# Regrouping the row-maximum chunks of causal attention: 384 and 128 columns of one head share a bank

**Profile.** The page is one execution under the profiler, slowest core; times in us unless marked ns, Lnnn a source line. Parts: engine busy times, 40 slices in busy tenths (PEclk is TensorE's granted clock), DMA queues, the critical chain, the costliest instruction groups (busy, mean ns, idle before and its releaser), DMA issues.

```text
span 2649.1 us, 60031 instructions
## 1 busy us (share of the span) xinstructions
PE 2375.5 (90%) x18363; PEld 1325.4 (50%) x18363; DVE 1810.4 (68%) x7946; ACT 1688.1 (64%) x2796; POOL 1780.6 (67%) x2141
## 2 busy tenths in 40 slices
PE   2899999999989878999999999988999999999888
PEld 1344444444448764544444545444444444444687
DVE  4788888888833247767667767767888888887222
ACT  2477777777755435555556555646777777777544
POOL 7679898989546554444445445556889898884565
PEclk9999999999989889999999999999999999999899
DMA  2343433434227684665655646423344343432576
GB/s 78 89 100 94 100 97 89 104 78 107 66 98 243 210 199 98 131 121 110 130 120 118 132 100 133 109 53 79 81 97 93 89 105 79 109 83 54 176 241 194
DMA packets 232049, 303.81 MB, mean 115 GB/s; under 512 B 26020, under 2 KB 194410, under 8 KB 222512
## 3 DMA queue, kind: packets, MB, share of 16 engines
q1 hardware_dynamic: 218752, 269.58, 43.4%
q0 software_dynamic: 12544, 29.47, 3.3%
q10 hardware_dynamic: 432, 0.92, 0.1%
HBM read 216.16 MB, written 86.86 MB: 114 GB/s over the span
## 4 chain that ended last, share of the span: by engine, by line
PE 58%; issue 10%; DVE 9%; ACT 6%; DMA 6%; SPq 5%; POOL 4%; DVEq 0%; POOLq 0%; ACTq 0%
PE ps_pv L1266 13%; PE ps_max L1244 12%; PE ps_scores L1226 10%; DVE masked L1522 6%; PE ps_mix L1139 5%; PE ps_mix L1145 4%; DMA qstack<-mT 4%; PE ps_scores L1324 4%; PE ps_scores L1314 4%; PE ps_scores L1229 3%; ACT probs L907 3%; PE ps_mix L1135 3%; SPq L543 2%; SPq L528 1%; ACT rot L932 1%
## 5 line engine op out<-in xcount | busy, mean ns | idle before, releaser
L1522 DVE CUSTOM_DVE_ANT_0 masked<-ps_max,con 128x512 bf16<-128x512 f32 (+3 forms) x3072 | 1394.8, 487 | 471.9 <-PE ps_max L1244 447.6
L907 ACT ACTIVATE probs<-ps_scores 128x1024 f32<-128x1024 f32 x960 | 972.0, 1019 | 409.0 <-PE ps_scores L1229 237.4
L1244 PE MATMUL ps_max<-kstack,qstack 112*128 112x512 bf16 (+3 forms) x3072 | 770.6, 306 | 76.0 <-DVE mx L1522 69.3
L699 POOL TENSOR_SCALAR_AFFINE_SELECT probs<-probs 128x512 f32<-128x512 f32 x768 | 477.8, 637 | 407.4 <-ACT probs L907 405.6
L1226 PE MATMUL ps_scores<-qstack,kstack 113*128 113x512 bf16 (+3 forms) x3072 | 672.4, 301 | 59.1 <-ACT probs L907 42.5
L1266 PE MATMUL ps_pv<-probs,vones 128*18 128x512 f32 (+3 forms) x6144 | 530.8, 441 | 11.3 <-POOL probs L699 11.3
L1244 PEld LDWEIGHTS ps_max<-kstack,qstack 112*128 112x128 bf16 x3072 | 259.0, 99 | 540.4 <-DVE mx L1522 394.7
L1226 PEld LDWEIGHTS ps_scores<-qstack,kstack 113*128 113x128 bf16 x3072 | 280.6, 98 | 211.6 <-ACT probs L907 43.5
L1229 PE MATMUL ps_scores<-qrope,krope 128*128 128x512 bf16 (+3 forms) x1024 | 271.7, 300 | 0.0
L1522 DVE DVE_READ_ACCUMULATOR2_ANT mx<- 128x1 f32 x3072 | 252.9, 82 | 0.0
L1266 PEld LDWEIGHTS ps_pv<-probs,vones 128*18 128x18 f32 x6144 | 123.5, 97 | 240.3 <-issue 199.6
(11 more groups left out here) (156 smaller groups left out, 3013.1 us busy)
## 6 DMA issues: line engine op xcount, KB each, us to landing
probs<-wexp_dram SPq DMA_DIRECT2D x76, 578.0 KB, 4.9
kstack<-k_dram SPq DMA_DIRECT2D x576, 64.0 KB
tok<-sorted_dram SPq DMA_DIRECT2D x76, 257.0 KB
q_dram<-qparts SPq DMA_DIRECT2D x48, 384.0 KB, 2.7
k_dram<-kparts SPq DMA_DIRECT2D x48, 384.0 KB, 2.6
qstack<-q_dram SPq DMA_DIRECT2D x96, 192.0 KB
qstack<-r_dram SPq DMA_DIRECT2D x64, 256.0 KB
kstack<-r_dram SPq DMA_DIRECT2D x64, 256.0 KB
```

The source lines that it names most:

```text
L699: last = pool.affine_select(out=v, in_=v, compare_op=ALU.is_ge, fill=0.0, base=0, pattern=[[0, 4], [1, P]], channel_multiplier=-1)
L907: act.activation(probs[quad % 2][:, piece, :], ps_scores[c % 2][:, :], ACT.Exp, scale=s["scale"])\
L1244: last = pe.matmul(ps[:, k * width:(k + 1) * width], qstack[par][0:s["krows"], h + k, i * P:(i + 1) * P], kstack[par][0:s["krows"], h + k, ...
L1522: last = dve.tensor_tensor_reduce(masked[n % 2][:, k * width:(k + 1) * width], ps_max[n % 2][:, k * width:(k + 1) * width], const("mask")[ ...
```

**Starting point.**

| | before |
|---|---|
| median of 3 runs | 2645.27 us (2642.64 to 2650.47) |
| profiled execution | 2650.8 us, its span 2649.1 us |
| TensorE (PE) busy | 2375.5 us, 90% |
| TensorE weight load (PEld) busy | 1325.4 us, 50% |
| VectorE (DVE) busy | 1810.4 us, 68% |
| ScalarE (ACT) busy | 1688.1 us, 64% |
| GpSimd (POOL) busy | 1780.6 us, 67% |

**Task.**

```python
scores = jnp.einsum('bhqd,bhkd->bhqk', q, k) / np.sqrt(HEAD_DIM)
causal = jnp.tril(jnp.ones((t, t), dtype=bool))
scores = jnp.where(causal, scores, -jnp.inf)
attn = jax.nn.softmax(scores, axis=-1)
out = jnp.einsum('bhqk,bhkd->bhqd', attn, v)
```

**Change tried.** A half of eight heads had 22 chunks: eight with one block of 512, eight with one block of 384, four with two blocks of 256, and two with four blocks of 128, in this order. It now has 20 chunks: eight with one block of 512, eight with a 384 block and the 128 block of the same head, and four with two blocks of 256, in this order. Every chunk has 512 columns. The matmuls and the reductions are the same in number and shape; the costs that `spread_maxima` uses follow the blocks, and the slots of the chunks follow the costs.

```diff
--- before.py
+++ after.py
@@ -52,8 +52,15 @@
 SLOTS = NCH
 
 
-MAXCHUNKS = [(i, h, n) for half in (0, 8) for i, n in ((3, 1), (2, 1), (1, 2), (0, 4))
-             for h in range(half, half + 8, n)]
+def chunks_of(half):
+
+    whole = [[(3, h)] for h in range(half, half + 8)]
+    filled = [[(2, h), (0, h)] for h in range(half, half + 8)]
+    pairs = [[(1, h), (1, h + 1)] for h in range(half, half + 8, 2)]
+    return whole + filled + pairs
+
+
+MAXCHUNKS = chunks_of(0) + chunks_of(8)
 NMAX = len(MAXCHUNKS)
 HALF = NMAX // 2
 MAX_FROM = -18
@@ -83,7 +90,7 @@
     for half in range(2):
         slots = range(MAX_FROM + half * SLOTS // 2, MAX_FROM + (half + 1) * SLOTS // 2)
 
-        costs = [n * (64 + (i + 1) * P) for i, h, n in MAXCHUNKS[half * HALF:(half + 1) * HALF]]
+        costs = [sum(64 + (i + 1) * P for i, h in blocks) for blocks in MAXCHUNKS[half * HALF:(half + 1) * HALF]]
         room = sum(work[slot % SLOTS] for slot in slots)
         for n in range(HALF):
             at, slot = room * sum(costs[:n]) / sum(costs), 0
@@ -1232,17 +1239,17 @@
 
             def max_chunk(b, par, n):
 
-                i, h, heads_in = MAXCHUNKS[n]
                 if n in (0, HALF):
                     half = n // HALF
                     pe.wait_ge((s["stack_in0"], s["stack_in1"])[half], STORE * s["stack_dmas"][half] * (b + 1))
                 if some(NMAX * b + n - 1):
                     pe.wait_ge(s["max_taken"], NMAX * b + n - 1)
-                width = (i + 1) * P
-                ps = ps_max[n % 2]
-                for k in range(heads_in):
-                    last = pe.matmul(ps[:, k * width:(k + 1) * width], qstack[par][0:s["krows"], h + k, i * P:(i + 1) * P],
-                                     kstack[par][0:s["krows"], h + k, 0:width], start=(k == 0), stop=True, skip_group_check=True)
+                at = 0
+                for i, h in MAXCHUNKS[n]:
+                    width = (i + 1) * P
+                    last = pe.matmul(ps_max[n % 2][:, at:at + width], qstack[par][0:s["krows"], h, i * P:(i + 1) * P],
+                                     kstack[par][0:s["krows"], h, 0:width], start=(at == 0), stop=True, skip_group_check=True)
+                    at += width
                 last.then_inc(s["max_ready"], 1)
 
             def pv(t, par, quad, piece):
@@ -1512,17 +1519,17 @@
 
             def max_chunk(b, n):
 
-                i, h, heads_in = MAXCHUNKS[n]
                 if n in (0, HALF):
                     if some(2 * b - 1 + n // HALF):
                         wait_alone(dve, s["mT_ready"], 2 * b - 1 + n // HALF, spare)
                 wait_alone(dve, s["max_ready"], NMAX * b + n + 1, spare)
-                width = (i + 1) * P
-                for k in range(heads_in):
-                    last = dve.tensor_tensor_reduce(masked[n % 2][:, k * width:(k + 1) * width],
-                                                    ps_max[n % 2][:, k * width:(k + 1) * width],
+                at = 0
+                for i, h in MAXCHUNKS[n]:
+                    width = (i + 1) * P
+                    last = dve.tensor_tensor_reduce(masked[n % 2][:, at:at + width], ps_max[n % 2][:, at:at + width],
                                                     const("mask")[:, T - width:T], 1.0, LOWEST, ALU.add, ALU.max,
-                                                    mx[:, i, h + k:h + k + 1])
+                                                    mx[:, i, h:h + 1])
+                    at += width
                 last.then_inc(s["max_taken"], 1)
 
             def normalise(b, pair):
```

**Effect.** Run time went up by 0.68%.

The changed kernel takes 2668.09 us (2656.66 to 2670.44), against 2645.27 us before. Over all executions the ratio is 1.0068 with a 95% interval of 1.0051 to 1.0085; the medians alone give 1.0086. It is slower. The profiled execution's span is 2666.4 us, 17.3 us more than before; the medians lie 22.8 us apart, because the execution profiled before was itself 5.5 us above its median.

The account below looks back on a forecast made before the run. TensorE was taken to bound the attention layers. Shorter bank waits would save 18 us, half of it taken because joined chunks hold banks longer: 2645 - 9 = 2636 us, 8 times in 10 between 2616 and 2654.

Parts of the forecast that it names:

- TensorE bounds the layers, and no work goes: Attention layers: TensorE busy 588 of 640 us, VectorE 518; matmuls and masked maxima unchanged, so neither busy sum moves.
- The 384 blocks wait most, and joined with the 128s they would wait like the 512s: TensorE's waits for VectorE's banks: 49 ns per 384 chunk falls to 26, over 768 chunks 18 us, half taken.
- the spreading prices a 384 block too low: Chunk costs in the spreading: VectorE needs 1.24 ns a unit for 384s, well under that for 128s, so it falls behind.
- The chunks stand evenly and further apart: Placement of chunks in attention layers: 384s and 128s put together even out, and chunks stand further apart; no separate size.
- the idle time before `ps_max`: TensorE standing still for a bank VectorE has not yet taken: 69.3 us in all, the ceiling of a gain.
- The way to a slower kernel that it named: Combined chunks hold banks about 0.2 us longer, adding some 25 ns to each of 768, 19 us: about 2664 us; slower 0.18.

**Why the prediction was wrong.**

**The main cause.** The kernel is slower because the new chunk sizes move one chunk a batch out of a slot where it cost nothing. A batch is worked off in 20 slots, each with its own scores, and a chunk's slot is worked out from the chunks' costs: the ten slots of a half are laid end to end, each as long as TensorE's other work in it, and a chunk goes to the slot in which its share of the costs begins. In the first and third layer slot 19 is a short one, with scores only, and covers the part from 0.700 to 0.733 of the second half. The old chunks began at 0.667, 0.719 and 0.771, so one fell into it. The new ones begin at 0.688 and 0.740, since each costs 640 of the half's 12288 units or 0.052, more than the slot is wide; none falls into it, and slot 0 gets three. In slot 19 TensorE waits for ScalarE's exponentials anyway: with or without the chunk it is 1.80 us from the scores before it to those behind it. In slot 0 the chunk has to be paid, and the stretch between the first two groups of scores grew from 2.75 to 3.33 us. In a batch of the usual length the other slots became 0.26 us shorter by the new grouping, so that the batch takes 43.20 us in place of 42.80. With that one chunk put back into slot 19 the changed kernel took 2639.56 us, against 2646.64 for the kernel before beside it; with a pair of 256 moved from slot 19 to slot 0 and nothing else changed, the old kernel took 2668.01 us, the time of the change. An empty slot is not by itself a loss: in the second layer the new sizes empty slots 9 and 19, and its batches took 47.94 us after 47.99.

**TensorE bounds the layers, and no work goes: right in the main.** In slots 18 and 19 it is ScalarE that sets TensorE's pace, and there the change lost its free place. VectorE's busy time is 1806.0 us after 1810.4, and the masked maxima have their old counts and mean lengths (688 ns for 512 columns, 554 for 384, 285 for 128). TensorE's busy time rose from 2375.5 to 2384.6 us with the same matmuls, so it is no measure of work here; the mean granted clock was 0.978 before and 0.976 after, and over the five traces the busy time runs from 2371.5 us at 0.980 to 2392.3 us at 0.973. The Trainium skill, in Perfetto Trace Analysis (the note at its head), calls matmul busy time a bad metric because matmuls are pipelined; no run here tests that reason.

**The 384 blocks wait most, and joined with the 128s they would wait like the 512s: right by the rows, and it is a gain; the reason given for it does not hold.** TensorE's idle time before the 384s fell from 37.6 to 17.2 us, 22 ns for each of 768, where 26 was forecast. From scores to scores slots 6 and 16, where runs of 384s stood, fell from 3.09 to 2.84 and from 3.00 to 2.67 us in the changed kernel; with the old grouping and one chunk moved from slot 19 to slot 0 they stayed at 3.10 and 3.00. The kernel with the chunk put back, which has the whole new grouping, is 7.1 us faster than the old one, where 9 was forecast. But a batch of the first or third layer took 42.75 us in it where it took 42.80 in the old one, as slot 0 took about 0.2 us more in it, so where most of the 7 us lie is not settled. The reason was that the spreading prices a 384 block too low, as VectorE needs 1.24 ns for a unit of its cost (64 + columns) against well under that for the 128s. The 1.24 is the whole length of one instruction, 555 ns, while the 128s were counted with their overlap. Where they follow without a gap, VectorE starts a 384 block 0.47 us after the last and a 128 block after 0.21 us, 1.05 and 1.09 ns a unit: the prices were about even already. What shortens slots 6 and 16 is open.

**The chunks stand evenly and further apart: this step failed.** The prediction took the spreading to be even because the costs had become so, and did not work out which slot each chunk begins in: three begin in slot 0 and none in slot 19, and slots 0 and 1 together are 0.66 us longer in a batch of the usual length. It also took the idle time before `ps_max` as all that the change could move. That idle time with VectorE named fell from 69.3 to 54.7 us while the kernel lost 23 us, because what was lost, a free place under ScalarE's wait, stood in no row of that group.

**The way to a slower kernel that it named, a bank held 0.2 us longer by each joined chunk, 2664 us: the time came close by chance, and the mechanism did not hold.** The grouping with its longer hold is all there in the changed kernel with one chunk put back into slot 19, which took 2639.56 us.

**What it did not see at all: the clock.** In the profiled execution four batches of layers 1 and 3 took about 45 us, 8.4 us together beyond the usual 43.20. In each the first scores had waited 1.44 to 1.70 us for the row of maxima, and the granted clock behind it was 0.50, 1.2 GHz. The Trainium skill, in TensorE: Matmul & The Clock Gate (Part 1: The HAM clock gate), describes these two levels and a clock that is throttled by default and released by activity; the trace agrees with the levels, 0.50 and 1.00. The wait alone does not decide it: waits of 1.50 and 1.63 us with slot 19 filled, and one of 1.48 us in the changed kernel, were followed by the full clock, while with the third chunk moved to slot 1 a wait of 1.33 us for ScalarE was followed by half of it. The clock has only part of the timed loss: at each mean granted clock that executions of both kernels had (0.975, 0.976, 0.978 and 0.980) the changed kernel was 9 to 15 us slower; at 0.980, for instance, it took 2656.66 us and the kernel before 2642.26 to 2646.55. The old grouping with slot 19 emptied took 2661.27 us at 0.980, with no such fall in steady batches, and 2666.46 to 2673.71 us at 0.975 and 0.976. So by estimate about half of the 23 us goes with a lower clock, and of the rest the longer usual batches are 24 times 0.40 us, or 9.6. With the chunk back in slot 19 both went; what makes the clock fall behind one wait and not behind another is open.

**What to carry to other kernels.**

Where a schedule is worked out from sizes, a change of the sizes is also a change of the schedule: write out which slot each piece falls into, old and new, before pricing anything else, and look for short slots that end up empty, above all where the engine waits for another. A piece of work costs nothing where its engine would wait anyway, so its price is read from start to start of the neighbours that pace the engine, not from its own row. The idle time before a group can fall while the kernel gets slower; if the spans disagree with it, cut both traces into periods and compare one period side by side.

**What was not expected of the hardware.**

A wait of about 1.5 us for a DMA, in a layer where TensorE is busy for 586 of 640 us, could be followed by half the clock, and by about 2 us more for that batch: 45.06 us in place of 43.20 behind a wait of 1.49 us. With slot 19 filled, waits of 1.50 and 1.63 us left batches of 43.14 and 43.27 us at the full clock.
